# Weighing the gathered rows of a scan step in one VectorE instruction

## The diff under test

In each scan step, before: the first of the four tiles is weighed ahead of the product with C, and the other three behind the saving of the state. After: all four tiles are weighed in one instruction ahead of the product with C, and nothing is weighed behind it. The semaphore prod_ready is given by the instruction that weighs the last tile.

```diff
--- before.py
+++ after.py
@@ -1292,13 +1292,12 @@
                             dve.tensor_tensor_scan(hseq[:, c2, :], d_a[:, c2, :], bx,
                                                    state[:, c2, dyn(s2 * 2 + u // 2, 1)], ALU.mult, ALU.add).then_inc(m["da_free"], 1)
                             gat.scores_max(dve, j + 1, nxt)
-                            gat.weigh(dve, j, u, 0, 1)
+                            gat.weigh(dve, j, u)
                             dve.wait_ge(m["da_free"], ONE + n + 3)
                             dve.wait_ge(m["hc_free"], ONE + n + 1)
                             dve.tensor_tensor(hc[:, c2, :], hseq[:, c2, :], psBC[:, 1, 0:T], ALU.mult).then_inc(m["unit_done"], 1)
                             dve.tensor_scalar(state[:, c2, dyn(s2 * 2 + u // 2, 1)], hseq[:, c2, T - 1:T], 1.0, None,
                                               ALU.mult).then_inc(m["scanned"], 1)
-                            gat.weigh(dve, j, u, 1, KT)
 
                     def end(pair, par, tt):
```

## The computation

```python
# edge part (GAT)
proj = (x @ gat_w.T).reshape(n, 4, 64)
e = leaky_relu(s_src[src] + s_tgt[tgt], 0.2)
exp_e = exp(e - max(e))
denom = segment_sum(exp_e, tgt)
agg = segment_sum(proj[src] * (exp_e / denom[tgt])[:, :, None], tgt)
# scan part (Mamba), 16 states for each of 256 channels
dA = exp(dt[:, :, None] * A);  dBx = (dt * xc)[:, :, None] * Bm[:, None, :]
h = dA_t * h + dBx_t;  y_t = h @ C_t          # over 6250 nodes
```

## Baseline

| what | value |
|---|---|
| median of 3 runs | 6346.27 us (6344.88 to 6350.47) |
| profiled execution: time, span | 6346.4 us, 6344.2 us |
| VectorE (DVE) busy | 3870.7 us, 61% |
| GpSimd (POOL) busy | 3530.2 us, 56% |
| TensorE matmul (PE) busy | 4372.8 us, 69% |
| ScalarE (ACT) busy | 2654.2 us, 42% |
| slices 7 to 22 of 40 (the loop with the scan) | PE 8, DVE 8, ACT 7, POOL 7 tenths, granted clock 9 |

### Its profile

One profiled execution on the slowest core, in us unless ns is written; L12 is line 12 of the kernel. 1 busy time (PEld: TensorE's weight loads), 2 busy tenths in 40 slices (PEclk: granted clock), 3 DMA queues, 4 the chain that ended last, 5 costly groups with the idle time before them and its releaser, 6 DMA issues. The chain is left out here.

```text
span 6344.2 us, 102597 instructions
## 1 busy us (share of the span) xinstructions
PE 4372.8 (69%) x20575; PEld 2736.9 (43%) x20576; DVE 3870.7 (61%) x9326; ACT 2654.2 (42%) x6604; POOL 3530.2 (56%) x3652
## 2 busy tenths in 40 slices
PE   4640375888888888888884666467777777777774
PEld 3530123444444445544443555434444444444442
DVE  4879376888888888888884677533333333333334
ACT  3039455777777777777772555400000000000000
POOL 0001103777777777777772111077777777777774
PEclk8555687999999999999997888766666666666665
DMA  4010233444444444444444111143333333333334
GB/s 126 19 52 34 83 110 126 121 120 120 120 120 120 120 114 114 119 121 121 119 109 145 35 46 43 48 113 107 107 106 106 106 107 107 106 106 106 107 107 143
DMA packets 299566, 644.08 MB, mean 102 GB/s; under 512 B 69222, under 2 KB 180083, under 8 KB 299379
## 3 DMA queue, kind: packets, MB, share of 16 engines
q0 software_dynamic: 175168, 489.84, 28.4%
q1 hardware_dynamic: 124339, 153.61, 7.5%
HBM read 565.79 MB, written 77.40 MB: 101 GB/s over the span
## 5 line engine op out<-in xcount | busy, mean ns | idle before, releaser
L1035 POOL DMA_INDIRECT ring<-row_d,idx_stage x1812 | 1757.6, 970 | 890.1 <-issue 496.1
L2013 POOL DMA_INDIRECT ring<-row_d,idx_stage x1712 | 1619.6, 946 | 683.3 <-issue 510.6
L2062 PE MATMUL psAcc<-ring,sel 128*128 128x260 f32 x3424 | 1578.8, 610 | 594.0 <-issue 280.2
L2062 PEld LDWEIGHTS psAcc<-ring,sel 128*128 128x128 f32 x3424 | 906.9, 292 | 1265.6 <-issue 732.4
L2048 DVE TENSOR_TENSOR acc<-acc,psAcc 128x260 f32 x856 | 363.6, 425 | 1375.7 <-PE psAcc L2062 1374.7
L1145 PE MATMUL psAcc<-wrow,sel 128*128 128x260 f32 x3616 | 1003.5, 400 | 0.4 <-DVE wrow L1132 0.4
L2019 ACT COPY idx_stage<-src_tbl 128x2 uint32 (+1 forms) x856 | 164.0, 192 | 1986.9 <-PE psAcc L2062 1961.3
L1145 PEld LDWEIGHTS psAcc<-wrow,sel 128*128 128x128 f32 x3616 | 629.0, 191 | 234.5 <-DVE wrow L1132 144.5
L1132 DVE TENSOR_TENSOR wrow<-ring,psW 128x780 f32<-128x780 f32 (+2 forms) x900 | 618.2, 687 | 1.0 <-ACT psW L1125 1.0
L1353 PE MATMUL psY<-hc,ident 128*128 128x448 f32 x896 | 459.6, 595 | 224.5 <-DVE hc L1298 224.1
L1045 ACT ACTIVATE square<-iota_b,dst_tbl 128x128 bf16<-128x128 bf16 x1820 | 580.8, 392 | 0.0
(11 more groups left out here) (332 smaller groups left out, 5935.3 us busy)
## 6 DMA issues: line engine op xcount, KB each, us to landing
ring<-row_d,idx_stage POOLq DMA_INDIRECT x3524, 2.8
xg<-in_x SPq DMA_DIRECT2D x14, 896.0 KB, 6.3
row_d<-rg SPq DMA_DIRECT2D x7, 924.0 KB, 5.0
row_d<-acc SPq DMA_DIRECT2D x7, 910.0 KB, 6.8
h_d<-hg SPq DMA_DIRECT2D x7, 896.0 KB, 8.3
keys<-key_d SPq DMA_DIRECT2D x1, 6272.0 KB, 18.4
xs<-hs_d SPq DMA_DIRECT2D x14, 448.0 KB, 5.0
sz_d<-sz SPq DMA_DIRECT2D x14, 448.0 KB, 5.4
```

Of the source, the lines that this page charges most:

```text
L1035: pool.indirect_dma_start(ring[:, u, t, :], None, row0_d, bass.IndirectOffsetOnAxis(idx_stage[:, u, t:t + 1], 0)).then_inc(gathered[u], 16)
L2013: pool.indirect_dma_start(ring1[:, u, t, :], None, row1_d, bass.IndirectOffsetOnAxis(idx1[:, u, t:t + 1], 0)).then_inc(gathered1[u], 16)
L2062: ins = pe.matmul(psAcc[:, p, 0:ROW], sel1[:, p, t, :], ring1[:, u, t, :], start=(t == 0), stop=(t == KT1 - 1))
```

## A guess before measuring

The prediction took GpSimd's gathers to bound the loop, four making a step of 5.1 us. VectorE's saving and delay both went into idle time, summing to 0 us, at most a few at tile ends: 6346 us, range 6330 to 6375.

## Timing with the edit

The kernel now needs 1.1% more time.

The changed kernel takes 6421.62 us (median of 4 runs, 6411.28 to 6430.62) against 6348.37 us before in the same comparison: ratio 1.0114, 95% interval 1.0096 to 1.0133. It is 73 us slower; the forecast was 6346 us with a range up to 6375.

A forecast was written before the change was run, and what follows sets the result against it.

The forecast's parts named there:

- GpSimd sets the pace, with 1.277 us a gather: GpSimd in the scan loop: 1757 gathers in 2243 us, 0.95 us execution and about 0.31 us issue each; four make the step.
- One VectorE instruction less saves nothing, since VectorE is off the path: VectorE, each step: idle 0.81 and 0.97 us ahead of its scores, so the removed instruction's saving becomes idle time.
- hc ends 0.8 us later, psBC follows it, and the product with B of every second step starts 0.45 us later: VectorE and TensorE: hc about 0.81 us later, psBC at 4.2 instead of 3.38, B product near 4.25 instead of 3.80.
- These 0.45 us fit into VectorE's idle time, so the pair of steps stays at 10.1 us: sum 0 us: VectorE over two steps: the delay fits before scores due at 8.82, the next step catches up; 0 us net.
- The strongest way to slower: the chain over hc, psBC, scan and weighing doesn't fit any more, 6436 us: Step pair: TensorE's sum and selection turn slip too, 0.4 us a pair over 224 pairs, 6436 us; chance of slower 0.17.
- prod_ready earlier brings nothing: The semaphore prod_ready: it comes earlier, but GpSimd was not waiting for it, so no time is gained.

## Afterwards

### Why the prediction was wrong

The main cause: GpSimd's gathers pace this loop, and a gather is held up while VectorE runs a scan whose two tensor operands (the decay d_a and the product with B, d_bx) both lie in SBUF. The change lets every second scan start about half a microsecond later in its step (its product with B starts 0.66 instead of 0.12 us after the scores), so the gather caught by it is held 0.55 us instead of 0.21 us. GpSimd is busy 1820.5 us with the same 1812 gathers instead of 1757.6 us: 62.9 of the 72.0 us by which the stretch from the first gather to the last grew. With every scan reading its second operand from PSUM and the rest of the instructions the same (its result y is then wrong), the changed kernel took 6325.56 us, less than the kernel before (6358.32 us in that comparison), and no gather took over 0.993 us. The other nine microseconds are longer idle gaps between gathers.

- *GpSimd sets the pace, with 1.277 us a gather.* Right. In the changed kernel it is 1.32 us a gather, and beyond the plain issue time all its gaps over 0.32 us come to 14 us.
- *One VectorE instruction less saves nothing, since VectorE is off the path.* Right. With one weighing of four tiles placed behind the saving of the state, the kernel took 6359.15 us, ratio 1.0001 (0.9992 to 1.0011).
- *hc ends 0.8 us later, psBC follows it, and the product with B of every second step starts 0.45 us later.* Right, and nearly in size: the median moved by 0.54 us. With psBC issued ahead of psY for half of those steps, 32 us of loss were left instead of 73, and the holds of that half fell from 50 to 22 us.
- *These 0.45 us fit into VectorE's idle time, so the pair of steps stays at 10.1 us: sum 0 us.* This step failed. The idle time did swallow nearly all of VectorE's delay, but the price of a gather was taken as a constant. It depends on where the scan falls: 1.277 us was a mean over gathers of 1.25 us and held ones. The sign was in the trace of before, a maximum of 1750 ns beside a median of 946, and was passed over.
- *The strongest way to slower: the chain over hc, psBC, scan and weighing doesn't fit any more, 6436 us.* Its time came close by coincidence; its mechanism holds for a small part only. With the same late chain and the scans reading PSUM the loop was faster than before the change. With that edit in both kernels, the one with the change is 16 us over the one without, with intervals that just overlap, and 11 us of that are long gaps between gathers. Without the edit such gaps add 14.1 us after the change and 4.7 us before, so some nine of the 73 us are this chain's, most of it at gaps 9 to 12 us behind the end of a tile.
- *prod_ready earlier brings nothing.* Right: the gathers' waits put down to the weighing were 60.0 us in 197 cases before, 0.30 us each, which is the plain issue time, so there was nothing to win. After the change they were 14.6 us in 21 cases; they are fewer, but six of them are now waits of 1.3 to 2.5 us.

The Trainium skill, "SBUF — State Buffer", section "SBUF: two separate sides", says that VectorE and GpSimd share a pair of SBUF ports under an exclusive lock, and that a VectorE instruction with two SBUF inputs takes part in it against a GpSimd instruction that reads SBUF. The trace agrees: only scans with d_a and d_bx in SBUF held a gather (162 to 0, and 178 to 0 before), each gather takes its indices from a tile in SBUF, and moving one operand of the scan to PSUM ended it. That a shared port is what joins the two engines was not itself measured here.

### What to carry to other kernels

Where GpSimd's indirect DMAs pace a loop, compare the maximum and the mean of their durations with the median: a mean of 970 over a median of 946 ns was 43 us of holds in 1812 gathers, and a maximum of 1750 ns shows what a shift can make of them. Before moving work on VectorE, look for its long instructions with both operands in SBUF (here a scan of 1.14 us) and ask where they will fall relative to the gathers. One operand in PSUM took the hold away: the kernel before ran 49 us faster so. That run left the product with B out of every second scan; a version with right results, which needs a place in PSUM for that product, was not built. Idle time on a busy engine that absorbs a delay is no proof that the delay is free.

### What the runs showed of the hardware

- A held gather ends at a fixed time after the scan's start: 1.89 to 1.91 us in both kernels, which is 0.75 us after the end of the 1.14 us scan. Between 1400 and 3335 us the held ones started 0.14 to 0.91 us after the scan did. In neither kernel was one held that started no more than 0.04 us after the scan, or 0.95 us and more after it. What the gather does at the moment at which it is held was not tried.
- The 1.23 us weighing (one SBUF operand, one PSUM operand) held no gather, although it was the longest VectorE instruction of the step. Three short ones read two SBUF operands too (0.15 to 0.18 us, 16 elements a partition); with the scans reading PSUM no gather took over 0.993 us, so they cost at most 0.05 us each time.
- The granted clock of TensorE between 1100 and 3300 us was 0.99 in the kernel before and 0.94 after, and 0.97 with the late chain and scans reading PSUM, which was faster than before. In stretches of 200 us with the clock at 0.96, 151 to 154 gathers ran in the kernel after and 159 or 160 in that one; so the lower clock did not set the time.
